# A graph layer and an attention layer in rounds of four graphs: masks of the second pair move to the attention step, and all engines get a new order of work

## The edit

The second pair of graphs of a group (2 and 3) is masked at the start of the next round, in the attention step, and no more at the end of the projections' step; its scores come last on TensorE in a round. The order of the calls is new on TensorE, ScalarE, VectorE and GpSimd, and with it the order of the ring's tiles and of the DMA turns. No operation is added or taken away, and no shape changes. The order of the DMA queue changes in the same way in every round; it is shown once.

```diff
@@ -48,8 +48,8 @@
 BACK = ["a0", "a1", "a2", "a3", "pr0", "pr1", "pr2", "pr3", "o20", "o21"]
 PROJ = ["xt0", "xt1", "q0", "q1", "k0", "k1", "v0", "v1"]
 ATTN = ["c0", "c1", "c2", "c3", "ct0", "ct1", "y0", "y1"]
-TILES = ["a0", "a1", "xt0", "xt1", "a2", "a3", "q0", "q1", "k0", "ht", "k1", "c0", "pr0", "pr1", "pr2", "pr3", "c1",
-         "o20", "o21", "c2", "c3", "s0", "s1", "ct0", "ct1", "px0", "y0", "y1", "v0", "px1", "v1", "skip"]
+TILES = ["a0", "xt0", "a1", "xt1", "a2", "a3", "q0", "q1", "k0", "k1", "ht", "c0", "c1", "pr0", "pr1", "pr2", "pr3",
+         "c2", "o20", "s0", "s1", "c3", "o21", "ct0", "ct1", "v0", "y0", "y1", "px0", "px1", "v1", "skip"]
 LAST_TILES = ["c0", "c1", "c2", "c3", "ct0", "ct1", "y0", "y1"]
 RING = 4
 
...
@@ -326,57 +326,57 @@
             load_adj(3)
             load_x(3)
             turn_high(0, 0)
+            turn_low(0, 0)
             load_mask(1)
-            turn_low(0, 0)
             turn_high(0, 1)
             turn_low(0, 1)
             turn_high(0, 2)
+            turn_low(0, 2)
+            load_adj(4)
             turn_high(0, 3)
-            load_adj(4)
-            turn_low(0, 2)
             turn_low(0, 3)
...
@@ -592,9 +592,11 @@
                 front, back, proj, attn, done = (n is not None for n in (f, b, p, j, o))
                 if back:
                     hidden(s, b, 0)
+                if proj:
+                    x1_transposed(s, p, 0)
+                if back:
                     hidden(s, b, 1)
                 if proj:
-                    x1_transposed(s, p, 0)
                     x1_transposed(s, p, 1)
                 if back:
                     hidden(s, b, 2)
@@ -605,49 +607,47 @@
                     queries_keys(s, p, "q", WQ, 0)
                     queries_keys(s, p, "q", WQ, 1)
                     queries_keys(s, p, "k", WK, 0)
+                    queries_keys(s, p, "k", WK, 1)
                 if front:
                     incidence_transposed(s, f)
-                if proj:
-                    queries_keys(s, p, "k", WK, 1)
                 if attn:
                     context(s, j, 0)
+                    context(s, j, 1)
+                if proj:
+                    score_pair(s, p, 0)
                 if back:
                     propagate_r(s, b, 0)
                     propagate_r(s, b, 1)
                     propagate_r(s, b, 2)
-                if proj:
-                    score_pair(s, p, 0)
-                if back:
                     propagate_r(s, b, 3)
                 if attn:
-                    context(s, j, 1)
+                    context(s, j, 2)
                 if back:
                     second_conv(s, b, 0)
-                    second_conv(s, b, 1)
-                if attn:
-                    context(s, j, 2)
-                    context(s, j, 3)
                 if front:
                     shared_edges(s, f, 0)
                     shared_edges(s, f, 1)
                 if attn:
+                    context(s, j, 3)
+                if back:
+                    second_conv(s, b, 1)
+                if attn:
                     context_transposed(s, j, 0)
                     context_transposed(s, j, 1)
                 if proj:
-                    score_pair(s, p, 1)
+                    values(s, p, 0)
+                if attn:
+                    output(s, j, 0)
+                    output(s, j, 1)
                 if front:
                     propagate_x(s, f, 0)
-                if attn:
-                    output(s, j, 0)
-                    output(s, j, 1)
-                if proj:
-                    values(s, p, 0)
-                if front:
                     propagate_x(s, f, 1)
                 if proj:
                     values(s, p, 1)
                 if front:
                     skip_bank(s, f)
+                if proj:
+                    score_pair(s, p, 1)
 
             def emit_last(s):
                 j, o = s.attn, s.done
@@ -767,41 +767,39 @@
                 front, back, proj, attn, done = (n is not None for n in (f, b, p, j, o))
                 if attn:
                     exponential(j, 0)
+                    exponential_full(j, 0)
                 if proj:
                     xt_high(s, p, 0)
                     xt_high(s, p, 1)
                 if back:
                     relu(b, 0)
                 if attn:
-                    exponential_full(j, 0)
+                    exponential(j, 1)
+                    exponential_full(j, 1)
                 if back:
                     relu(b, 1)
                     relu(b, 2)
-                if attn:
-                    exponential(j, 1)
+                if proj:
+                    queries_keys(s, p, "q", q, 0, 0)
                 if back:
                     relu(b, 3)
                 if attn:
-                    exponential_full(j, 1)
-                if proj:
-                    queries_keys(s, p, "q", q, 0, 0)
+                    exponential(j, 2)
+                if proj:
                     queries_keys(s, p, "q", q, 0, 1)
                     queries_keys(s, p, "k", k, 1, 0)
+                if attn:
+                    exponential_full(j, 2)
+                if proj:
+                    queries_keys(s, p, "k", k, 1, 1)
                 if back:
                     scaled_propagator(b)
                 if attn:
-                    exponential(j, 2)
-                if proj:
-                    queries_keys(s, p, "k", k, 1, 1)
-                if attn:
-                    exponential_full(j, 2)
+                    exponential(j, 3)
+                    exponential_full(j, 3)
                 if back:
                     pr_high(s, b, 0)
                     pr_high(s, b, 1)
-                if attn:
-                    exponential(j, 3)
-                    exponential_full(j, 3)
-                if back:
                     pr_high(s, b, 2)
                     pr_high(s, b, 3)
                 if back and not later(b):
@@ -1082,101 +1079,106 @@
             def emit(s):
                 f, b, p, j, o = s.front, s.back, s.proj, s.attn, s.done
                 front, back, proj, attn, done = (n is not None for n in (f, b, p, j, o))
+                if attn:
+                    mask_scores(s, j, 2)
                 if back:
                     node_scales(b)
                 if attn:
                     row_max(s, j, 2)
                 if back:
                     pre_activation(s, b, 0)
-                    pre_activation(s, b, 1)
+                if attn:
+                    mask_scores(s, j, 3)
                 if proj:
                     xt_low(s, p, 0)
                     xt_low(s, p, 1)
                 if back:
+                    pre_activation(s, b, 1)
+                    hidden_stats(s, b, 0)
                     pre_activation(s, b, 2)
-                    hidden_stats(s, b, 0)
                     pre_activation(s, b, 3)
                     hidden_stats(s, b, 1)
+                if attn:
+                    row_max(s, j, 3)
+                if back:
                     hidden_stats(s, b, 2)
                     hidden_stats(s, b, 3)
                     hidden_variance(s, b)
                 if back and not later(b):
                     row_constants()
-                if attn:
-                    row_max(s, j, 3)
                 if done:
                     output_stats(o)
-                if front:
-                    incidence(s, f)
                 if attn:
                     softmax_sums(s, j, 0)
                 if done:
                     output_variance(o)
                 if attn:
+                    softmax_sums(s, j, 1)
+                if front:
+                    incidence(s, f)
+                if attn:
                     context(s, j, 0)
+                if proj:
+                    mask_scores(s, p, 0)
+                if attn:
+                    context(s, j, 1)
+                if back:
+                    pr_low(s, b, 0)
+                    pr_low(s, b, 1)
                 if front:
                     edge_degrees(f)
                 if back:
-                    pr_low(s, b, 0)
-                    pr_low(s, b, 1)
-                if proj:
-                    mask_scores(s, p, 0)
-                    mask_scores(s, p, 1)
-                if back:
                     pr_low(s, b, 2)
+                if attn:
+                    softmax_sums(s, j, 2)
+                if proj:
+                    row_max(s, p, 0)
+                if back:
                     pr_low(s, b, 3)
-                if proj:
-                    row_max(s, p, 0)
+                if attn:
+                    context(s, j, 2)
                 if back and not later(b):
                     centred_weights()
                     projections_low()
                 if back:
                     residual_add(s, b, 0)
-                if attn:
-                    softmax_sums(s, j, 1)
-                if back:
```

(129 more changed lines are left out.)

## The program it belongs to

```python
def _L0_gnn_ref(x, adj, W1, b1, gamma, beta, W2, b2):
    def hypergraph_conv(x, adj, W, b):
        N, C, _ = adj.shape
        H = (adj != 0).astype(x.dtype)
        w = adj.reshape(N, -1)[:, :C]
        xw = jnp.einsum('ncd,hd->nch', x, W)
        Dn = jnp.einsum('nce,ne->nc', H, w)
        Dn = jnp.where(Dn > 0, 1.0 / Dn, 0.0)
        Be = H.sum(axis=1)
        Be = jnp.where(Be > 0, 1.0 / Be, 0.0)
        m = Be[:, :, None] * jnp.einsum('nce,nch->neh', H, xw)
        out = Dn[:, :, None] * jnp.einsum('nce,neh->nch', H, m)
        return out + b
    h = jax.nn.relu(hypergraph_conv(x, adj, W1, b1))
    h = layer_norm(h, gamma, beta)
    y = hypergraph_conv(h, adj, W2, b2)
    return y + x

def _L1_gnn_ref(x, adj_matrix, bond_matrix, Wq, bq, Wk, bk, Wv, bv, Wo, bo, seq_len):
...
    scores = jnp.einsum('bhqd,bhkd->bhqk', q, k) * SCALE
    mask = (adj_matrix + bond_matrix)[:, None, :, :]
    scores = scores * mask
    attn = jax.nn.softmax(scores, axis=-1)
    ctx = jnp.einsum('bhqk,bhkd->bhqd', attn, v)
    ctx = ctx.transpose(0, 2, 1, 3).reshape(b, seq_len, EMBED_DIM)
    return jnp.einsum('bse,fe->bsf', ctx, Wo) + bo

x = _layernorm(x + _L0_gnn_ref(x, adj, ...), axis=-1)
x = _layernorm(x + _L1_gnn_ref(x, adj, adj, ..., 128), axis=-1)
```

## Where the time went without the edit

| | |
|---|---|
| time, median of 3 runs (lowest to highest) | 1269.36 us (1269.04 to 1270.93) |
| the profiled execution: its own time / span | 1268.02 / 1265.9 us |
| TensorE busy | 1197.4 us (95%) |
| VectorE busy | 1102.4 us (87%) |
| GpSimd busy | 986.6 us (78%) |
| ScalarE busy | 843.7 us (67%) |
| mean granted TensorE clock | 0.975 |
| chain that ended last | PE 91%, DVE 2%, POOL 2%, issue 2% |
| TensorE busy in the first 120 us / from 120 to 1140 us / in the last 126 us | 96.8 / 1019.6 / 81.0 us |

### Profiler output for the unedited kernel

The page is one execution under the profiler, slowest core; times in us unless marked ns, Lnnn a source line. Parts: engine busy times, 40 slices in busy tenths (PEclk is TensorE's granted clock), DMA queues, the critical chain, the costliest instruction groups (busy, mean ns, idle before and its releaser), DMA issues.

```text
span 1265.9 us, 35426 instructions
## 1 busy us (share of the span) xinstructions
PE 1197.4 (95%) x12183; PEld 1084.5 (86%) x12183; DVE 1102.4 (87%) x2652; ACT 843.7 (67%) x1478; POOL 986.6 (78%) x753
## 2 busy tenths in 40 slices
PE   6799999999999999999999999999999999999743
PEld 5689898899998989999898999989899998988742
DVE  5778999999999999999999999999999999998763
ACT  3355768666677776667777666676866667787543
POOL 3558788888888888888888888888888888888550
PEclk9899999999999999999999999999999999999875
DMA  4013554344345434444553344455334435443334
GB/s 136 33 37 74 101 117 100 92 99 98 81 109 116 112 87 99 99 88 94 116 116 87 95 99 99 83 116 116 93 95 100 97 79 116 116 99 71 80 67 92
DMA packets 340360, 120.50 MB, mean 95 GB/s; under 512 B 272624, under 2 KB 339824, under 8 KB 340336
## 3 DMA queue, kind: packets, MB, share of 16 engines
q1 hardware_dynamic: 340336, 120.18, 41.7%
HBM read 36.25 MB, written 16.78 MB: 42 GB/s over the span
## 4 chain that ended last, share of the span: by engine, by line
PE 91%; DVE 2%; POOL 2%; issue 2%; ACT 1%; DMA 1%; SPq 0%; ACTq 0%; POOLq 0%; DVEq 0%
PE ring L433 57%; PE ring L502 9%; PE ring L568 6%; PE scores L557 5%; PE ring L484 5%; PE ring L577 3%; PE ring L522 3%; PE ring L468 2%; PE ring L459 1%; DMA p_nat<-in_w1t 1%; POOL res L1297 1%; POOL res L1290 0%; ACT x L751 0%; DVE mx L1064 0%; DMA p_lo<-p_nat 0%
## 5 line engine op out<-in xcount | busy, mean ns | idle before, releaser
L1315 POOL TENSOR_TENSOR p_nat<-sm,p_nat 128x1024 f16<-128x1024 f32 x124 | 265.7, 2153 | 87.1 <-ACT sm L743 87.1
L1309 POOL TENSOR_TENSOR sm<-sm,mx 128x1024 f32<-128x1024 f32 x128 | 241.4, 1896 | 0.0
L1245 POOL TENSOR_TENSOR z_rstd<-z_var,neg_half 128x2 f32<-128x2 f32 (+1 forms) x96 | 78.5, 817 | 106.5 <-DVE z_var L1005 82.4
L1057 DVE TENSOR_TENSOR sm<-scores,adj_mask 128x1024 f32<-128x1024 f32 x128 | 153.2, 1218 | 7.7 <-PE scores L557 7.7
L1064 DVE TENSOR_REDUCE mx<-sm 128x8 f32<-128x1024 f32 x128 | 155.0, 1212 | 0.0
L735 ACT ACTIVATE p_nat<-sm,p_bias 128x1024 f16<-128x1024 f32 x128 | 147.0, 1148 | 1.6 <-POOL sm L1309 1.6
L743 ACT ACTIVATE sm<-sm,p_bias 128x1024 f32<-128x1024 f32 x128 | 147.2, 1150 | 1.2
L673 ACT ACTIVATE PT<-ring 128x256 f32<-128x256 f32 x64 | 24.0, 383 | 178.9 <-PE ring L468 178.7
L502 PE MATMUL ring<-PTr,r 128*128 128x128 f32 x1024 | 130.2, 280 | 0.0
L673 ACT ACTIVATE v_hi<-ring 128x512 f16<-128x512 f32 x64 | 38.4, 599 | 134.7 <-PE ring L433 134.7
L502 PEld LDWEIGHTS ring<-PTr,r 128*128 128x128 f32 x1024 | 119.2, 192 | 3.8
(11 more groups left out here) (148 smaller groups left out, 3744.2 us busy)
## 6 DMA issues: line engine op xcount, KB each, us to landing
x_in<-in_x SPq DMA_DIRECT2D x32, 512.0 KB, 3.7
out_dram<-y_out SPq DMA_DIRECT2D x32, 512.0 KB, 4.3
adj_in<-in_adj SPq DMA_DIRECT2D x32, 256.0 KB, 3.1
adj_mask<-in_adj SPq DMA_DIRECT2D x32, 256.0 KB, 2.9
p_hi<-p_nat SPq DMA_TRANSPOSE x128, 3.1
p_lo<-p_nat SPq DMA_TRANSPOSE x128, 3.3
p_nat<-in_w_proj SPq DMA_DIRECT2D x1, 1024.0 KB, 10.6
p_nat<-in_w1t SPq DMA_DIRECT2D x1, 512.0 KB, 7.2
```

Source lines behind the costliest of these rows:

```text
L1057: V.tensor_tensor(sm[:, g, :, :, :], scores[:, :, g % 2, :, :], adj_mask[:, g, :].unsqueeze(1).unsqueeze(1).broadcast_to([128, QT, DT, C]) ...
L1309: P.tensor_tensor(sm[:, g, :, :, :], sm[:, g, :, :, :], mx[:, g, :, :].unsqueeze(3).broadcast_to([128, QT, DT, C]), ALU.subtract).then_inc ...
L1315: P.tensor_tensor(p_nat[:, 1, g, :, :].rearrange("p h c -> p (h c)"), sm[:, g, :, :, :].rearrange("p h t c -> p (h t c)"), p_nat[:, 0, g, ...
```

## Expected

TensorE was taken to bound the steady rounds, at 36.68 us each. The terms +8 +3 -3 -3 +1 = +6 gave about 1275 us, range 1263 to 1286; faster 0.27, within 0.2% 0.16, slower 0.57.

## On the chip

Run time went up by 1.9%.

| | before | after |
|---|---|---|
| time, median (lowest to highest) | 1270.14 us (1269.04 to 1271.7) | 1294.45 us (1292.84 to 1295.18) |
| ratio to before | | 1.0189, 95% interval 1.0171 to 1.0206 |
| span of the profiled execution | 1265.9 us | 1292.8 us |
| start of the incidence transposes in round 4 | 100.13 us | 106.36 us |
| the same in round 32 | 1127.87 us | 1155.71 us |

The account below looks back on a forecast made before the run.

Parts of the forecast that it names:

- The bound: Steady rounds: TensorE is busy for all 36.68 us of a round, so a new order can only open gaps.
- small further gaps of about 0.1 us each, +3: Steady rounds: VectorE's masks and maxima ahead of pre-activations, and x1's transposes behind two exponentials, cost +3 us.
- The x1 step: Transposes of x1: less work covers their unchanged path, so TensorE waits 0.2 to 0.35 us in about 28 rounds, +8.
- The start: Second and third rounds: the POOL row term and residual start one second-convolution tile earlier, about -3 us.
- The end: Near the end: half of a 5.24 us wait comes back, -3; the last attention step loses about 1.
- The masks: VectorE: masks 2 and 3 and their maxima precede the pre-activations; 2.9 us of slack leaves only small gaps.

## Afterwards

### Why the prediction was wrong

The forecast was 1275 us, slower by 6; it came to 1294.45, slower by 24 (ratio 1.0189, 95% interval 1.0171 to 1.0206). The direction was right. Point by point:

**The bound.** TensorE was said to bound the steady rounds, so that a new order could only open gaps. That held, and it is what made the direction right: a round went from 36.705 to 37.477 us, with the same matmuls.

**The main cause of the measured outcome, and the step that failed.** The prediction went through one dependency, x1, and put "small further gaps of about 0.1 us each, +3" for all the others. This term was mis-sized. The steady rounds lost 28 x 0.77 = 21.6 us, and about 0.7 us of the 0.77 stands in two of these further gaps. The larger is the second context tile's. The change puts this tile right behind the first, and at the same time puts the load of the next masks between graph 0's low turn and graph 1's turns in the DMA queue, in a stretch where the queue goes from one turn to the next without a pause, at 1.24 us each. The low half of graph 1 that GpSimd had ready at 666.75 was issued at 667.49 and landed about 3.1 us later; TensorE waited 0.30 to 0.33 us for it in each round and then needed 0.16 more for the tile. With the mask load put back ahead of graph 0's low turn, and nothing else, the kernel took 1280.26 us (ratio 1.0082, interval 1.0065 to 1.0099) and the round 36.946 us, and that wait was gone. That is 14 of the 24 us. This was in the diff as a moved line, and its price was to be had from the rows of the queue; the prediction didn't look at them.

**A second gap.** The output tiles wait for the context's low half. Before, a score pair and a tile of the propagation of x stood between, 2.2 us; now one values tile of 1.44 us does. From the end of the context's first transposes (647.59) the copy and the two subtractions take until 649.68, 2.09 us, and the second transposes with that values tile fill 1.89. TensorE shows 0.24 us of idleness a round here. It is the only wait left in the kernel with the mask load put back, which is still 0.24 us a round above before. That it makes all of that remainder is likely, but it wasn't removed in that kernel.

**Gaps do not simply add.** With the output tiles' wait alone taken away, the kernel took 1289.77 us and the wait ahead of the second context tile grew from 7.9 to 12.8 us in 24 rounds. With both hidden tiles ahead of the transposes again it took 1290.68, the steady round stayed at 37.44, and that same wait grew to 13.7. In these two and in the changed kernel the second context tile began 3.42 to 3.45 us after the turn of its low half was issued. So the late low half paced the round, and time won elsewhere ran into the wait for it. With all three of these places mended at once (the score pair moved between the first two context tiles to cover the late half), the kernel took 1276.08 us, ratio 1.0051, and the round 37.00.

**The x1 step.** The transposes of x1 were to find less work ahead of them, a score pair and one hidden tile in place of two hidden tiles. Predicted was a wait of 0.2 to 0.35 us a round, +8. The prediction's own numbers gave less: a path of 2.61 us against 2.5 us of work is a gap of 0.1, or 3 us in all. That is what came: the weight load's idle time grew from 0.29 to 0.39 us. The last values tile with the two hidden tiles takes 4.44 us for 4.24 as well, but how much of this is waiting isn't shown. Undoing the hidden tile's move gave nearly nothing in the steady rounds (37.48 to 37.44).

**The start.** Predicted -3, measured +6.2 before round 4. Two mistakes. The row term was said to start one second-convolution tile earlier because its inputs do. But it overwrites the residual that the last residual sum still reads, and that sum stayed behind the last of these tiles, which now comes later, behind the shared-edge tiles. So GpSimd waited for it in nearly every round (66.4 us in 31), and the gain didn't come. And one hidden tile now stands behind the first transposes of x1, while TensorE waits up to 3.8 us for x1 with nothing else to do. With both hidden tiles and the second pre-activation ahead again, the row term of the third round began at 80.02 (84.05 in the changed kernel, 80.69 before) and round 4 at 100.92 instead of 106.36, so about 5 of the 6.2 us are this tile's place. Kernels that are alike up to there differ by 2 us at this point.

**The end.** Predicted were -3 from a wait for a turned exponential and +1 for two masks more in the last step; measured was -0.9 in all from round 32 on. The waits of the context tiles that the profile labels "issue" fell there from 14.7 to 10.9 us, about as predicted, and other waits took most of it back.

**The masks.** The two masks and maxima ahead of the pre-activations were charged almost nothing. In the changed kernel that is near the truth: with three quarters of these masks' products left out it took 1291.51 us, ratio 1.0186, the round 0.16 us shorter. But the same move made alone in the old order took 1307.81 us, ratio 1.0315: a mask more before the first pre-activation makes the third hidden tile wait 0.84 us a round for its bank. The new TensorE order has a score pair and the first transposes of x1 in that stretch, and shows no such wait. So, given the masks' new place, the other new orders save some 16 us of the 40 (by the ratios), and the changed kernel ends between the kernel before and the one with the masks alone moved.

The Trainium skill, "Perfetto Trace Analysis", section "Optimization Strategy", says to find the gaps on the busiest engine and which semaphore ends them. The trace agrees, with one turn of it: the 0.30 us gap was labelled "issue", and only the queue's own rows (issue at 667.49, 3.1 us to land, tile at 670.91) pointed to what ended it. The same section says that a gap which repeats can mean too little SBUF or PSUM for the next tile. Here it didn't: the gap repeated in every round and went with one swap in a queue, at the same buffers.

What stays open is the last 0.24 us a round in the kernel with the mask load put back, and why GpSimd's and ScalarE's new orders give the low halves just in time and no sooner; no run undid those orders by themselves.

### What to carry to other kernels

Where an engine has no idle time at all, price a reorder by making the list of every consumer whose cover (the work that the engine has ahead of it) shrinks, with producer path and cover side by side, and include the queue that issues DMAs: each 1.24 us turn ahead in that queue was part of the path here. Do not add the gaps up or take them off one by one; here the latest input paced the loop, and mending another gap fed the wait for it. Check the name that a profile gives for a wait against the counts that the kernel waits for: with the hidden tiles moved back, the wait named after a key copy was one for a DMA. When an operation is moved, look for what overwrites its inputs as well as for what reads its output.

### What the runs showed of the hardware that was not expected

The same 382 matmuls took 36.83 us instead of 36.68 in a round at full granted clock (1.00). Most of it is the second context tile, which took 0.76 us behind its wait for 0.60. Beside it the time of a tile changed with its neighbours, to both sides: the two tiles of the propagation of x took 1.78 us in one piece and 1.09 and 0.89 apart, a hidden tile behind a score pair 1.60 for 1.40; and with the score pair between the first two context tiles the second took 0.70 us for 0.60 and the propagate tile behind it 0.99 for 0.94.

One turn holds the DMA queue for 1.24 us and a plain load for 0.39, or 0.59 us up to the next issue (665.55 to 666.14). So one more load ahead can cost as much as a context tile (0.60): with the mask load out of the stretch, the turn behind came 0.65 us earlier.
